# A numerator moved ahead of an output addition in VectorE's order of work

### Which function is being tuned?

```python
# RWKV time mixing, of which one position of the pipeline is one scan step over (C, B)
ww = u + kt
qq = jnp.maximum(pp, ww)
e1 = jnp.exp(pp - qq)
e2 = jnp.exp(ww - qq)
out = (e1 * aa + e2 * vt) / (e1 * bb + e2)        # numerator / denominator
...
x = x + jnp.einsum('tbc,oc->tbo', r * wkv, Wo)
...
vv = jnp.einsum('tbf,of->tbo', jnp.square(jax.nn.relu(kk)), Wcv)
x = x + rr * vv                                    # channel mixing
...
# cross attention (top 32 of 77), state-space layer, gelu network, norms: gives x
...
# last step of the layer
w = (weights >= 0.0).astype(x.dtype) * 2.0 - 1.0
y = jnp.einsum('bsi,oi->bso', x, w)
y = y * scale + bias                               # "output" adds this bias
y = jnp.clip(y, -MAX_VAL, MAX_VAL)
x = x + y
```

### Which lines change?

In VectorE's round, `numerator(t)` stands ahead of `output(p)` instead of behind it. The denominator, the reciprocal and the gated product stay behind `output(p)`. Nothing is added or removed, and no other engine's order changes.

```diff
@@ -1985,10 +1985,11 @@
                     take(j, 1)
                 if 0 <= i < B:
                     scale_out(i)
+                if t < B:
+                    numerator(t)
                 if 0 <= p < B:
                     output(p)
                 if t < B:
-                    numerator(t)
                     denominator(t)
                     invert(t)
                     gated(t)
```

### What did one profiled run look like?

The page is one execution under the profiler, slowest core; times in us unless marked ns, Lnnn a source line. Parts: engine busy times, 40 slices in busy tenths (PEclk is TensorE's granted clock), DMA queues, the critical chain, the costliest instruction groups (busy, mean ns, idle before and its releaser), DMA issues.

```text
span 1825.7 us, 28075 instructions
## 1 busy us (share of the span) xinstructions
PE 1617.4 (89%) x8632; PEld 1318.5 (72%) x8632; DVE 1282.6 (70%) x4255; ACT 915.4 (50%) x1949; POOL 637.5 (35%) x1005
## 2 busy tenths in 40 slices
PE   6899999997599999969889999999999999998775
PEld 4677777776589999945647877777777777776554
DVE  3467777765257676324668999989999899987752
ACT  2444444442142222237646776667776666763321
POOL 1122322223101001133435555655665655542111
PEclk9899999998799999989999999999999999999876
DMA  9991000000896565652120000000000000000000
GB/s 277 289 290 53 18 13 13 12 13 24 271 296 206 165 193 185 193 202 68 34 78 1 14 19 19 19 19 7 14 20 19 19 14 9 5 14 13 7 6 12
DMA packets 145498, 143.47 MB, mean 79 GB/s; under 512 B 22609, under 2 KB 128546, under 8 KB 145095
## 3 DMA queue, kind: packets, MB, share of 16 engines
q1 hardware_dynamic: 128343, 119.78, 21.5%
q10 hardware_dynamic: 13936, 13.50, 2.3%
q0 software_dynamic: 3072, 8.39, 1.4%
HBM read 87.71 MB, written 53.94 MB: 78 GB/s over the span
## 4 chain that ended last, share of the span: by engine, by line
PE 30%; DVE 19%; issue 4%; ACT 2%; POOL 1%; DMA 0%; POOLq 0%; DVEq 0%; ACTq 0%
PE E_pK L2348 6%; PE E_pY L2295 3%; PE E_pK L2307 3%; PE E_pS L2418 3%; PE E_pY L2467 3%; DVE E_wk L1850 3%; DVE E_ex L1782 2%; DVE E_m L1843 2%; PE E_pY L2438 2%; PE E_pU L2429 2%; PE E_pY L2307 1%; PE E_pT L2289 1%; PE E_pY L2358 1%; DVE E_st L1715 1%; PE E_pU L2457 1%
## 5 line engine op out<-in xcount | busy, mean ns | idle before, releaser
L1296 ACT ACTIVATE F_uT<-F_puT,F_b 128x128 f32<-128x128 f32 x312 | 88.3, 371 | 200.1 <-PE F_puT L1353 135.9
L1353 PEld LDWEIGHTS F_puT<-F_hT,F_W 128*128 128x128 f32 x1248 | 147.0, 195 | 9.9 <-DVE F_hT L1091 7.8
L1353 PE MATMUL F_puT<-F_hT,F_W 128*128 128x128 f32 x1248 | 148.8, 278 | 5.4 <-DVE F_hT L1091 5.4
L1599 POOL TENSOR_SCALAR E_var<-E_mv 128x2 f32<-128x2 f32 x80 | 40.5, 507 | 313.3 <-DVE E_mv L1719 310.9
L1366 PE MATMUL F_py<-C_W,F_uT 128*128 x624 | 141.2, 379 | 0.6 <-DVE C_shared L1103 0.6
L2358 PE MATMUL E_pY<-E_Wcv,E_hid 128*128 128x256 f32 x512 | 116.7, 381 | 14.3 <-DVE E_tB L1936 11.4
L1366 PEld LDWEIGHTS F_py<-C_W,F_uT 128*128 128x128 f32 x624 | 115.5, 190 | 15.1 <-issue 1.0
L2457 PE MATMUL E_pU<-E_xT,E_W 128*128 128x256 f32 x512 | 120.1, 389 | 5.5 <-ACT E_hid L2191 3.3
L2467 PE MATMUL E_pY<-E_W,E_hid 128*128 128x256 f32 x512 | 122.1, 394 | 0.0
L2358 PEld LDWEIGHTS E_pY<-E_Wcv,E_hid 128*128 128x128 f32 x512 | 94.9, 190 | 32.0 <-issue 20.3
L2348 PE MATMUL E_pK<-E_cmix,E_Wck 128*128 128x256 f32 x512 | 115.7, 380 | 0.0
(11 more groups left out here) (432 smaller groups left out, 4160.1 us busy)
## 6 DMA issues: line engine op xcount, KB each, us to landing
F_W<-in_L_ffn_W SPq DMA_DIRECT2D x39, 1024.0 KB, 5.7
sorted_x<-zero SPq DMA_DIRECT2D x8, 4096.0 KB, 31.7
C_W<-in_L_ffn_W ACTq DMA_DIRECT2D x8, 1024.0 KB, 8.0
F_xs<-sorted_x SPq DMA_DIRECT2D x39, 128.0 KB, 2.7
F_b<-in_L_ffn_b SPq DMA_DIRECT2D x39, 128.0 KB, 3.1
sorted_y<-C_shared ACTq DMA_DIRECT2D x39, 128.0 KB, 2.9
context_film<-E_W SPq DMA_DIRECT2D x16, 308.0 KB
out<-E_tB SPq DMA_DIRECT2D x16, 256.0 KB, 2.2
```

Source lines behind the costliest of these rows:

```text
L1296: last = nc.scalar.activation(uT[:, i % 2, f, :], p_uT[:, i % 2, half, (f % 4) * P:(f % 4 + 1) * P], ACT.Gelu, bias=b1[:, i % 2, f:f + 1])
L1353: last = nc.tensor.matmul(p_uT[:, i % 2, half, (f % 4) * P:(f % 4 + 1) * P], W1[:, i % WB, kb, f * P:(f + 1) * P], hT[:, i % 2, kb, :], st ...
```

### What were the times without the change?

| | |
|---|---|
| median of three runs | 1827.41 us (1822.42 to 1830.81) |
| profiled execution, its own time | 1827.41 us |
| its span in the trace | 1825.7 us |
| TensorE matmul busy | 1617.4 us (89%) |
| VectorE busy | 1282.6 us (70%) |
| ScalarE busy | 915.4 us (50%) |
| GpSimd busy | 637.5 us (35%) |
| mean granted clock of TensorE | 0.948 |

### Did it help?

Change in run time: +0.65%.

The kernel became slower by a little: the median is 1836.52 us (1833.8 to 1847.13, nine runs) against 1826.34 us for the kernel before, measured beside it. The ratio is 1.0065, with a 95% interval of 1.0041 to 1.0091. The two medians are 10.2 us apart, where 6 to 7 us were forecast.

A forecast was written before the change was run, and what follows sets the result against it. VectorE was taken to pace the half where the change acts, TensorE the rest of each 54.2 us period. 12 periods times 0.5 to 0.6 us gave 6 to 7 us more: 1834 us, range 1823 to 1845.

The forecast's parts named there:

- VectorE saves time by itself: Ahead of the output addition: numerator fills 0.35 us idle, an independent addition hides about 0.1 us; VectorE gains some 0.45 us a period.
- The delay passes through TensorE to the gate operation: Output addition and channel output start about 2.1 us later; the gate operation waits until 1309.9 instead of starting at 1308.9.
- The round gets 0.5 to 0.6 us longer, twelve times: VectorE's work behind the gate operation comes later in 12 periods with both operations: 6 to 7 us in sum.
- TensorE's delay fits into its later idle time: At the wait for the averaged attention weights, TensorE's delay of about 1.9 us fits into its idle 2.09 us.
- the other side: Whole kernel slower by over 0.5%, chance 0.31.

### Why was the prediction right in its mechanism and short in its sum?

**The cause.** Moving the numerator ahead of the output addition made the kernel 10.2 us slower, 1836.52 against 1826.34 us (ratio 1.0065, interval 1.0041 to 1.0091). The kernel's second layer runs in rounds of about 54 us, and twelve of them hold both operations. The loss comes from TensorE's wait for the shared PSUM bank: the channel output (TensorE's product for the channel mixing) may not be written until VectorE's output addition has read the projection out of the bank, and VectorE now reads it 2.07 us later in the round. The gate operation, VectorE's first to read the channel output, then waits for it. That the wait is the cause and not the order of VectorE's work was shown by giving the projection a bank of its own: with it the same reordering took 1809.17 us against 1822.99 us for the old order, a gain instead of a loss. In the profiled executions the twelve rounds grew by 10.6 us: 7.7 us by this wait, which also swallows what VectorE had gained, and 2.9 us by falls of TensorE's clock that follow its longer idle time.

**VectorE saves time by itself.** The prediction said that the numerator fills an idle gap ahead of the output addition and that VectorE gains 0.45 us a round. Right, and undersized: the gain is 0.6 us. The addition that waited on the projection had started 0.60 us after the start of the operation before it; the numerator starts 0.17 us after it. So the gap was worth 0.43 us, not the 0.35 us of idle time that the row names. The rest comes from the independent addition between the numerator and the denominator (0.60 us from one start to the next instead of 0.72). With only two of the four numerator operations ahead, VectorE gets all of this and TensorE's channel output is only 0.73 us later; that kernel took 1814.07 us, 0.992 of before. Two operations were enough for the whole gain, and all four turned it into a loss.

**The delay passes through TensorE to the gate operation.** The prediction had the channel output 2.1 us later and the gate operation, behind a wait of about 1 us, 0.5 us later. Right: the channel output came 2.06 us later, VectorE waited 1.07 us, and the gate operation started 0.55 us later. The numbers of the rows carried this: a wait that was not in the trace before, since TensorE had finished 1.4 us before VectorE came to the gate operation, follows once the delay is set against that lead.

**The round gets 0.5 to 0.6 us longer, twelve times.** Nearly right: 0.64 us, as the addition behind the gate operation also takes 1.12 us instead of 1.05. Twelve times this is 7.7 us. With the gaps of both orders filled, so that the clock did not fall in the first eleven rounds, the difference was 0.63 us in each of them.

**TensorE's delay fits into its later idle time.** As time this was right: TensorE's wait later in the round, for the averaged attention weights, shrank from 2.09 to 0.81 us, and TensorE did not set the end of that half. But here the sum had its fault. It counted idle time as a place to hide the delay and did not ask what idle time does to the clock. TensorE's longest idle time in a round moved to a place ahead of 24 instructions that VectorE now waits for, and grew from 2.09 to 2.94 us. Behind it the granted clock fell to half, the level of 1.2 GHz, in 7 of 12 rounds; before, it fell in 3 of 12, behind the wait for the weights, and in the last of these once more behind a wait of 2.27 us. A fall makes the 24 instructions up to 1.7 us longer (7.10 instead of 5.42 in the round looked at) and the round about 1.25 us longer. The seven long rounds cost about 8.8 us where the three had cost about 5.9, so the falls add 2.9 us to the 7.7 us, and the two make up the 10.6 us by which the twelve rounds grew. These counts are from one profiled execution of each kernel; how many falls the others had is not shown.

That idle time is what brings the falls was shown by filling it. With six extra matmuls whose result is not used, the gap shrank to 0.35 us and no fall came behind it in any of the twelve rounds; the kernel with the change took 1826.13 us, 10.4 us less for more work (its ratio to before went from 1.0065 to 1.0011). Four extra matmuls in the old order's gap took away the falls behind that one too, and its twelve rounds shrank by 5.7 us; its median of 1821.23 us is not clear of noise (ratio 0.9949 to 1.0006). The Trainium skill, in "TensorE: Matmul & The Clock Gate", section "HAM oscillation — how this bites in real kernels", describes this pattern for waits on DMA: a wait between bursts of matmuls lets the clock drop, and the next burst starts at half rate. The trace agrees in the main, with 0.50 behind a gap of 2.94 us, though here the wait is for VectorE, and in the round looked at the half rate began only about 1.3 us into the next burst.

**The chances.** "Within 0.5%" was held likeliest with 0.62, and the time came out 0.65% slower, by the ratio of the runs; the other side had 0.31. The 7.7 us of the wait alone would be 0.42%, inside the half per cent, so the term that the sum left out, the falls of the clock, decided between the two. The range held the time. That VectorE's gain came out larger than forecast, 0.6 instead of 0.45 us, changed nothing here, since the gate operation waits for TensorE.

### What carries over to other kernels?

Where stages take turns in one PSUM bank, the operation that reads the bank out is urgent for the engine that waits to write it, even if nobody needs its result soon. Before something is moved ahead of it, compare how early the waiting engine is at its own next meeting point with how much later it will start; here TensorE had 1.4 us to spare, less the 0.6 us by which VectorE itself comes earlier, and a bank read 0.7 us later gained while one read 2.1 us later lost. When TensorE gets a longer wait, look at the granted clock behind the places where it idles already, and add the price of a fall, not only the wait.

### What did the runs show of the hardware beyond the expected?

The length of a gap alone does not decide whether the clock falls. Gaps of 2.94 us were followed by a fall in 7 of 12 rounds, gaps of about 2.08 us in 3 of 12; in the kernel whose longest regular gap was 1.61 us no round of the twelve had one. The round just ahead of the twelve has the same gap, 2.67 or 2.68 us ahead of the turning of the averaged weights, in all eight kernels: four of the profiled executions show a fall behind it, the other four none. The runs do not separate the longest gap from the idle time of the whole round, which shrank together with it; what sets off a fall stays open. A fall lasts for a few microseconds after work has come back: 0.77, 0.50 and 0.88 in the three stretches of 2 us behind the gap.

An addition of VectorE with two SBUF operands is slower while GpSimd works. Timeline of the kernel after the change, VectorE and then GpSimd, in a round without a fall:

```profile
1312.25 1.12 DVE L1813 SCALAR_TENSOR_TENSOR E_X<-E_gate,E_X 128x512 f32<-128x512 f32 x1
```
```profile
1311.55 1.27 POOL L1641 TENSOR_TENSOR E_X<-E_X,E_L_xattn_b_norm_out 128x512 f32<-128x512 f32 x1
1312.79 1.72 POOL L1646 TENSOR_TENSOR E_xb<-E_fo,E_L_xattn_b 128x512 f32<-128x512 f32 x1
```

And in a round with a fall, where VectorE comes 1.7 us later and GpSimd is done at 1146.93 us:

```profile
1146.85 0.69 DVE L1813 SCALAR_TENSOR_TENSOR E_X<-E_gate,E_X 128x512 f32<-128x512 f32 x1
```
```profile
1145.67 1.26 POOL L1646 TENSOR_TENSOR E_xb<-E_fo,E_L_xattn_b 128x512 f32<-128x512 f32 x1
```

VectorE's addition takes 1.12 us beside GpSimd's and 0.69 us without, and GpSimd's 1.72 instead of 1.26. This is why a fall that delays the gate operation by 1.69 us lengthens the round by only 1.25 us. The Trainium skill, "Advanced Engine Details and Errata", section "GPSIMD Details", says that GpSimd shares a read and a write interface with VectorE and that instructions of VectorE with two SBUF inputs conflict with it; the durations here agree: before the change the gate operation, which reads one operand from PSUM, took 0.67 us though GpSimd was at work beside it (1308.99 to 1310.59 us), and the addition behind it, with both in SBUF, took 1.05 us. No run took the conflict away by itself.
